# Set-up of a graph layer on eight cores: constants as columns, split products for two rows, another order on each engine

### What does this kernel compute?

```python
Wh = h @ W                                   # 8192 x 256
e = leaky(Wh @ a_src + (Wh @ a_dst).T)       # 8192 x 8192
attn = softmax(where(adj > 0, e, -9e15)); h_attn = attn @ Wh
B, C, dt = split(Wh @ W_bcdt + b_bcdt, 3)    # 128 columns each
ab = softmax(dt + A) * B @ abp_w + abp_b
h_part, z = split((Wh * ab) @ W_hz + b_hz, 2)
hs = (h_part * silu(z) + h_part * D) @ out_w + out_b
hs = hs * (1 + (C @ cp_w + cp_b))
g = sigmoid(silu(ln([h_attn, hs] @ g1_w)) @ g2_w)
out = ln(x + ln(g * h_attn + (1 - g) * hs + silu(ln(Wh @ fe1_w)) @ fe2_w))
```

### Which lines change?

The constants `cp_w`, `cp_b` and `D` come as columns of the one small table instead of four broadcast loads, and the columns C of W_bcdt come transposed as `wct`. The product of these columns with `cp_w` and the constant c0 are made on TensorE (`constants`) instead of VectorE (`c_weights` before). The s and c rows become split products. GpSimd makes the low parts of W_hz. The loads have a new order, with two chunks of x ahead of W_hz, and TensorE, ScalarE and VectorE have new orders; `out_part(0)` moves behind all of `hz(1, ...)` and is taken in pieces around the two extreme steps. At the seam, VectorE makes the second tile's weights and the first tile's low part ahead of the last two state steps.

```diff
-LOW_AT = {"W": ("low_v", 1), "W_bcdt": ("low_p", 1), "W_hz": ("low_v", 3)}
-
-
-JOBS = [("wh", 0), ("wd", 0), ("dt", 0), ("wh", 1), ("dt_turn", 0), ("dt", 1), ("b", 0), ("s", 0), ("dt_turn", 1), ("a_turn", 0), ("c", 0), ("b", 1), ("abp", 0),
-        ("a_turn", 1), ("s", 1), ("c", 1), ("hz0", 0), ("abp", 1), ("hz1", 0), ("hz2", 0), ("hz3", 0),
-        ("hz0", 1), ("hz1", 1), ("out", 0), ("hz2", 1), ("max", 0), ("hz3", 1), ("ext", 0), ("out", 1)]
+LOW_AT = {"W": ("low_v", 1), "W_bcdt": ("low_p", 1), "W_hz": ("low_p", 3)}
+
+
+JOBS = [("wh", 0), ("wd", 0), ("wh", 1), ("wc", 0), ("dt", 0), ("b", 0), ("dt_turn", 0), ("dt", 1), ("b", 1), ("s", 0), ("dt_turn", 1), ("a_turn", 0), ("c", 0),
+        ("abp", 0), ("s", 1), ("a_turn", 1), ("c", 1), ("abp", 1), ("hz0", 0), ("hz1", 0), ("hz2", 0), ("hz3", 0),
+        ("hz0", 1), ("hz1", 1), ("hz2", 1), ("hz3", 1), ("out", 0), ("max", 0), ("ext", 0), ("out", 1)]
...
-    rows = early("rows", [P, 2 * S])
-    cpw_row, bc_row = rows[:, 0:S], rows[:, S:2 * S]
+    wct = early("wct", [P, F])
     tiny = keep["tiny"]
-    cpb, D_col, c0, wc, cdot, in512, one = (tiny[:, a:b] for a, b in ((0, 1), (1, 2), (2, 3), (3, 5), (8, 9), (9, 10), (10, 11)))
+    c0, in512, one = (tiny[:, a:b] for a, b in ((2, 3), (9, 10), (10, 11)))
+    sc_hi, sc_lo = early("sc_hi", [P, 2 * FK], F32R), early("sc_lo", [P, 2 * FK], F32R)
...
         weight("W")
         xt(0)
+        sp.dma_start(col[:, :], d["columns"]).then_inc(sem["in_col"], 16)
+        sp.dma_start(wt_sb[:, :, :], d["wt"].rearrange("(k p) c -> p k c", p=P)).then_inc(sem["in_wt"], 16)
+        xt(1)
+        sp.dma_start(wct[:, :], d["wct"]).then_inc(sem["in_wct"], 16)
         weight("W_bcdt")
-        sp.dma_start(wt_sb[:, :, :], d["wt"].rearrange("(k p) c -> p k c", p=P)).then_inc(sem["in_wt"], 16)
-        sp.dma_start(col[:, :], d["columns"]).then_inc(sem["in_col"], 16)
-        xt(1)
+        scan(0)
+        scan(1)
+        sp.dma_start(abp_w[:, :], d["abp_w"]).then_inc(sem["in_abp_w"], 16)
         weight("W_hz")
-        for t, n in ((cpw_row, "cp_w"), (bc_row, "b_c"), (cpb, "cp_b"), (D_col, "D")):
-            sp.dma_start(t, d[n].partition_broadcast(P)).then_inc(sem["in_rows"], 16)
+        scan(2)
+        scan(3)
         weight("out_w")
-        sp.dma_start(abp_w[:, :], d["abp_w"]).then_inc(sem["in_abp_w"], 16)
-        for c in range(X_SLOTS):
-            scan(c)
         for c in range(X_SLOTS, TILES // SCAN):
...
+        for k in range(FK):
+            pool.wait_ge(sem["weight_hi"], HIGH_AT["W_hz"] + k)
+            nc.gpsimd.tensor_tensor(lo["W_hz"][:, k], raw["W_hz"][:, k], hi["W_hz"][:, k].bitcast(F32), ALU.subtract).then_inc(sem["low_p"], 1)
...
-        def spread(g, job, lhs, reader, signal):
-
-            pe.wait_ge(sem["wh"], g * FK + FK)
+        def constants():
+
+            pe.wait_ge(sem["in_wct"], 16)
+            out = bank(pe, "wc", 0, 0, "sc_lo", 2)
+            for k in range(FK):
+                nc.tensor.matmul(out[:, k:k + 1], wct[:, k * P:(k + 1) * P], column("cp_w"), start=True, stop=True)
+            nc.tensor.matmul(out[:, FK:FK + 1], column("b_bcdt", 1).broadcast_to([P, P]), column("cp_w"), start=True, stop=True).then_inc(sem["wc_mm"], 1)
+
+        def spread(g, job, at, reader, signal):
+
+            pe.wait_ge(sem["sc_lo"], at // FK + 1)
             out = bank(pe, job, g, 0, reader, g + 1)
             for k in range(FK):
-                last = nc.tensor.matmul(out, lhs(k).broadcast_to([P, P]), wh[:, g, k], start=(k == 0), stop=(k == FK - 1))
+                pe.wait_ge(sem["wh_hi"], g * FK + k + 1)
+                pe.wait_ge(sem["wh_lo"], g * FK + k + 1)
+                lhs_hi, lhs_lo = (t[:, at + k:at + k + 1].broadcast_to([P, P]) for t in (sc_hi, sc_lo))
+                nc.tensor.matmul(out, lhs_hi, wh_hi[:, g, k], start=(k == 0), stop=False)
+                nc.tensor.matmul(out, lhs_lo, wh_hi[:, g, k], start=False, stop=False)
+                last = nc.tensor.matmul(out, lhs_hi, wh_lo[:, g, k], start=False, stop=(k == FK - 1))
             last.then_inc(sem[signal], 1)
 
         def s_row(g):
-            spread(g, "s", lambda k: column("a_src", k), "s_bc", "s_mm")
+            spread(g, "s", 0, "s_bc", "s_mm")
 
         def c_row(g):
-            pe.wait_ge(sem["wc"], FK)
-            spread(g, "c", lambda k: wc[:, k:k + 1], "c1", "c_mm")
+            spread(g, "c", FK, "c1", "c_mm")
...
-        def out_part(g):
+        def out_part(g, upto):
             pe.wait_ge(sem["in_out_w"], 16)
-            out = [bank(pe, "out", g, b, "hs", g * FK + b + 1) for b in range(FK)]
-            for k in range(DK):
+            if out_made[g] == 0:
+                outs[g] = [bank(pe, "out", g, b, "hs", g * FK + b + 1) for b in range(FK)]
+            for k in range(out_made[g], upto):
                 pe.wait_ge(sem["u"], g * DK + k + 1)
                 for b in range(FK):
-                    last = nc.tensor.matmul(out[b], raw["out_w"][:, k, b * P:(b + 1) * P], sz[:, g, k], start=(k == 0), stop=(k == DK - 1))
+                    last = nc.tensor.matmul(outs[g][b], raw["out_w"][:, k, b * P:(b + 1) * P], sz[:, g, k], start=(k == 0), stop=(k == DK - 1))
                 last.then_inc(sem["out_mm"], 1)
+            out_made[g] = upto
...
-        project(0), wd_row(), dt(0), project(1), dt_turn(0), dt(1), b_part(0), s_row(0), dt_turn(1), a_turn(0), c_row(0), b_part(1), abp(0), a_turn(1)
-        s_row(1), c_row(1), hz(0, 0), abp(1), hz(0, 1), hz(0, 2), hz(0, 3)
-        hz(1, 0), hz(1, 1), out_part(0), hz(1, 2), turn_extremes(), hz(1, 3, (0,)), spread_extremes(), hz(1, 3, (1,)), out_part(1)
+        project(0), wd_row(), project(1), constants(), dt(0), b_part(0), dt_turn(0), dt(1), b_part(1), s_row(0), dt_turn(1), a_turn(0), c_row(0)
+        abp(0), s_row(1), a_turn(1), c_row(1), abp(1), hz(0, 0), hz(0, 1), hz(0, 2), hz(0, 3)
+        hz(1, 0), hz(1, 1), hz(1, 2), hz(1, 3), out_part(0, 1), turn_extremes(), out_part(0, 2), spread_extremes(), out_part(0, 4), out_part(1, 4)
...
-        high("W"), xt_high(0), high("W_bcdt"), wh_parts(0), xt_high(1)
-        act.wait_ge(sem["wd_mm"], 1)
-        nc.scalar.copy(wd[:, :], made("wd", 0)[:, 0:F]).then_inc(sem["wd"], 1)
-        high_part("W_hz", 0), dt_copy(0), wh_parts(1), high_part("W_hz", 1), softmax(0), dt_copy(1), b_copy(0), s_copy(0), softmax(1)
-        b_copy(1), c_copy(0), h0_high(0), s_copy(1), c_copy(1), h0_high(1)
+            nc.scalar.activation(sz[:, g, m], sz[:, g, m], ACT.Identity, bias=column("D")).then_inc(sem["sd"], 1)
+
+        def s_high():
+            act.wait_ge(sem["in_col"], 16)
+            nc.scalar.copy(sc_hi[:, 0:FK], col[:, COLUMN_AT["a_src"]:COLUMN_AT["a_src"] + FK]).then_inc(sem["sc_hi"], 1)
+
+        def c_high():
+            act.wait_ge(sem["wc_mm"], 1)
+            nc.scalar.copy(sc_hi[:, FK:2 * FK], made("wc", 0)[:, 0:FK]).then_inc(sem["sc_hi"], 1)
+
+        def wd_copy():
+            act.wait_ge(sem["wd_mm"], 1)
+            nc.scalar.copy(wd[:, :], made("wd", 0)[:, 0:F]).then_inc(sem["wd"], 1)
+
+        high("W"), xt_high(0), s_high(), xt_high(1), wh_parts(0), wd_copy(), high("W_bcdt"), wh_parts(1)
+        c_high(), dt_copy(0), b_copy(0), softmax(0), dt_copy(1), b_copy(1), softmax(1), high_part("W_hz", 0), s_copy(0), high_part("W_hz", 1)
+        c_copy(0), h0_high(0), s_copy(1), c_copy(1), h0_high(1)
...
-        def low_hz(k):
-            dve.wait_ge(sem["weight_hi"], HIGH_AT["W_hz"] + k)
-            nc.vector.tensor_tensor(lo["W_hz"][:, k], raw["W_hz"][:, k], hi["W_hz"][:, k].bitcast(F32), ALU.subtract).then_inc(sem["low_v"], 1)
-
         def dt_bias():
 
             dve.wait_ge(sem["in_col"], 16)
             nc.vector.tensor_tensor(dt_b[:, :], column("b_bcdt", 2), column("A"), ALU.add).then_inc(sem["c_consts"], 1)
 
+        def s_weights():
+
+            dve.wait_ge(sem["sc_hi"], 1)
+            nc.vector.tensor_tensor(sc_lo[:, 0:FK], col[:, COLUMN_AT["a_src"]:COLUMN_AT["a_src"] + FK], sc_hi[:, 0:FK].bitcast(F32), ALU.subtract).then_inc(sem["sc_lo"], 1)
+
         def c_weights():
 
-            dve.wait_ge(sem["in_rows"], 64)
-            stt(out=junk[:, 0, 0:S], in0=bc_row, scalar=1.0, in1=cpw_row, op0=ALU.mult, op1=ALU.mult, accum_out=cdot).then_inc(sem["c_consts"], 1)
-            dve.wait_ge(sem["c_consts"], 2)
-            nc.vector.tensor_scalar(c0, cdot, cpb, 1.0, ALU.add, ALU.add).then_inc(sem["c_consts"], 1)
-            dve.wait_ge(sem["in_W_bcdt"], 16)
-            for k in range(FK):
-                stt(out=junk[:, 1, k * S:(k + 1) * S], in0=raw["W_bcdt"][:, k, S:2 * S], scalar=1.0, in1=cpw_row, op0=ALU.mult, op1=ALU.mult,
-                    accum_out=wc[:, k:k + 1]).then_inc(sem["wc"], 1)
+            dve.wait_ge(sem["sc_hi"], 2)
+            nc.vector.tensor_scalar(c0, made("wc", 0)[:, FK:FK + 1], column("cp_b"), 1.0, ALU.add, ALU.add).then_inc(sem["c_consts"], 1)
```

(49 more changed lines are left out.)

### What did one profiled run look like?

One profiled execution on the slowest core, in us unless ns is written; L12 is line 12 of the kernel. 1 busy time (PEld: TensorE's weight loads), 2 busy tenths in 40 slices (PEclk: granted clock), 3 DMA queues, 4 the chain that ended last, 5 costly groups with the idle time before them and its releaser, 6 DMA issues.

```text
span 378.2 us, 6669 instructions; the slowest of 8 cores (369.7 to 378.2 us)
## 1 busy us (share of the span) xinstructions
PE 335.2 (89%) x2419; PEld 309.0 (82%) x2419; DVE 296.5 (78%) x531; ACT 219.6 (58%) x378; POOL 47.7 (13%) x57
## 2 busy tenths in 40 slices
PE   0939999979999999997999998999988999999830
PEld 0626575649999999997999898999988999999720
DVE  1356899769999999886999999999844245349996
ACT  3554372544645556846877775774356682597611
POOL 0100000000000000015000000000014114347642
PEclk9979999998999999998999999999999999999875
DMA  6895469807989999579999988970000000000002
GB/s 121 240 280 220 169 221 278 323 0 243 291 257 322 330 304 319 220 219 299 340 356 331 320 259 285 300 270 0 4 2 3 2 0 2 2 0 3 0 29 83
DMA packets 24485, 68.52 MB, mean 181 GB/s; under 512 B 2304, under 2 KB 15488, under 8 KB 19328
## 3 DMA queue, kind: packets, MB, share of 16 engines
q1 hardware_dynamic: 24448, 68.06, 55.5%
HBM read 67.00 MB, written 1.05 MB: 180 GB/s over the span
## 4 chain that ended last, share of the span: by engine, by line
PE 66%; DVE 15%; DMA 6%; issue 6%; SPq 2%; ACT 2%; POOL 2%; POOLq 0%; DVEq 0%; ACTq 0%
PE ps L746 14%; PE ps L743 12%; PE ps L742 11%; PE ps L128 7%; PE ps L129 6%; PE ps L130 6%; DVE ring_w_lo L844 4%; DVE ring_m L838 4%; PE ps L385 4%; DMA tiny<-D 3%; DMA ring_xt_slot<-xt_slices 3%; PE ps L331 2%; PE ps L1102 1%; DVE gate_num L1301 1%; DVE gate_bn L1278 1%
## 5 line engine op out<-in xcount | busy, mean ns | idle before, releaser
L742 PE MATMUL ps<-ring_g_hi,ring_w_hi 128*128 128x258 f32 x512 | 127.8, 286 | 2.6 <-ACT ring_w_hi L763 2.6
L743 PE MATMUL ps<-ring_g_lo,ring_w_hi 128*128 128x258 f32 x512 | 127.0, 285 | 0.0
L742 PEld LDWEIGHTS ps<-ring_g_hi,ring_w_hi 128*128 128x128 f32 x512 | 98.3, 192 | 3.0 <-issue 3.0
L743 PEld LDWEIGHTS ps<-ring_g_lo,ring_w_hi 128*128 128x128 f32 x512 | 98.6, 193 | 0.2 <-issue 0.2
L763 ACT ACTIVATE ring_w_hi<-ring_m 128x1024 fp32r<-128x1024 f32 x64 | 67.5, 1055 | 36.1 <-DVE ring_m L838 36.0
L838 DVE SCALAR_TENSOR_TENSOR ring_m<-he,q_all,ring_adj 128x1024 f32<-128x1024 f32 x64 | 82.5, 1289 | 1.9 <-ACT he L475 1.9
L844 DVE SCALAR_TENSOR_TENSOR ring_w_lo<-ring_m,ring_w_hi 128x1024 fp32r<-128x1024 f32 x64 | 78.9, 1232 | 6.0 <-ACT ring_w_hi L763 6.0
L746 PE MATMUL ps<-ring_g_hi,ring_w_lo 128*128 128x258 f32 x512 | 73.6, 287 | 4.7 <-DVE ring_w_lo L844 4.6
L746 PEld LDWEIGHTS ps<-ring_g_hi,ring_w_lo 128*128 128x128 f32 x512 | 66.7, 191 | 6.3 <-DVE ring_w_lo L844 6.3
L757 ACT ACTIVATE ring_g_hi<-ring_x_in,f_all 128x258 fp32r<-128x258 f32 x64 | 32.1, 503 | 26.1 <-PE ps L746 21.0
L851 DVE SCALAR_TENSOR_TENSOR ring_g_lo<-ring_x_in,f_all,ring_g_hi 128x258 fp32r<-128x258 f32 x64 | 31.9, 498 | 1.1 <-ACT ring_g_hi L757 1.1
(11 more groups left out here) (200 smaller groups left out, 595.2 us busy)
## 6 DMA issues: line engine op xcount, KB each, us to landing
ring_adj<-adj_chunks SPq DMA_DIRECT2D x32, 1024.0 KB, 8.2
early_x_sb<-x_chunks SPq DMA_DIRECT2D x8, 1024.0 KB, 11.6
ring_x_in<-x_chunks SPq DMA_DIRECT2D x32, 256.0 KB, 8.7
ring_xt_slot<-xt_slices SPq DMA_DIRECT2D x16, 512.0 KB, 9.2
early_xt_raw<-xt_own SPq DMA_DIRECT2D x4, 256.0 KB, 7.5
long_W_hz_raw<-W_hz SPq DMA_DIRECT2D x1, 1024.0 KB, 11.3
late_g_w_raw<-g_w SPq DMA_DIRECT2D x1, 1024.0 KB, 8.9
late_fe_w_raw<-fe_w SPq DMA_DIRECT2D x2, 512.0 KB, 16.2
```

The costliest lines, as they stand in the source:

```text
L742: nc.tensor.matmul(ps[:, s, 0:FE], w, g_hi[:, t % GR], start=begin, stop=False)
L743: nc.tensor.matmul(ps[:, s, 0:FE], w, g_lo[:, t % GR], start=False, stop=False)
```

### How long did it take before?

| | before |
|---|---|
| the profiled execution's own span, slowest core | 378.2 us |
| spans of the eight cores | 369.7 to 378.2 us |
| TensorE busy | 335.2 us, 89% |
| VectorE busy | 296.5 us, 78% |
| ScalarE busy | 219.6 us, 58% |
| GpSimd busy | 47.7 us, 13% |
| moved by DMA | 68.52 MB, mean 181 GB/s |

### What was expected?

TensorE was taken to set the set-up's pace from 26.4 us; 6.1 us idle, up to 1.7 clock, 1.4 rows and 1 to 2 seam, less about 1, made 9 to 10 us: 371 us expected, likely 366 to 377.

### Faster or slower?

New time over old: 0.9946, so faster.

| | before | after |
|---|---|---|
| median of 11 runs each | 378.28 us | 376.37 us |
| ratio of the undisturbed runs | | 0.9946, 95% interval 0.9926 to 0.9966 |
| profiled execution, slowest core | 378.2 us | 375.4 us |
| spans of the eight cores, mean | 373.3 us | 371.2 us |

The kernel is faster by half a per cent: 1.9 us between the medians, 2.0 us by the ratio, where 9 to 10 us were added up. Medians here include some runs with a lower clock on one die; the ratios leave those out.

A forecast was written before the change was run, and what follows sets the result against it.

The forecast's parts named there:

- TensorE's standing still: Set-up: TensorE idles 6.1 us while VectorE waits for the last small broadcast load; removing these loads gains all 6.1 us.
- the sum: Set-up and seam on TensorE: idle time, lower clock, s and c rows and seam, less about 1 us, make 9 to 10 us.
- Only about 1 us was set against the gains: Set-up on TensorE: tiny constant products and waits for the later-landing W_bcdt cost about 1 us.
- the low clock: Set-up after TensorE's idle time: some eight and a half pieces at 0.43 instead of 0.23 us; up to 1.7 us gained.
- The strongest way to the other side: Set-up: scores wait for x chunks and hold the state branch, GpSimd delivers W_hz low parts late; 384 us.
- VectorE must keep up: Set-up on VectorE: losing the 6.1 us wait and some work brings its extremes some 9 us earlier, covered by output products.
- 3.4 us of work that was to go: Set-up on VectorE: about 2.4 us of low parts of W_hz and about 1 us of constants go.
- 371 us: Whole kernel: expected time, likely between 366 and 377 us; faster by over 2% with a chance of 0.63.
- a row of s or c: Set-up on TensorE: four rows at 1.72 us become six pieces of 0.23 us, 1.38 us each; 1.4 us gained.
- waits of TensorE for the low part of W_bcdt: Set-up: W_bcdt lands later; its waits and the tiny constant products together cost about 1 us.
- the seam gave 2.3 us: Seam: the first tile's low part, made behind the state steps, held TensorE; 1 to 2 us to be gained.
- only shifted: Attention loop and last stage: both should only shift in time.

### Why the gain was 2 us and not 9

The main cause: the new set-up reached the state branch (its first `abp` product) 4.5 us earlier on the mean of the cores and gave all of it back before the attention loop, whose first product starts at 75.4 us after the change and 75.3 before. GpSimd's new work slowed VectorE just where `ab`, the input of the second group's `abp` product, stood queued, so TensorE stood still for 3.1 us on every core; a lower clock behind that stop and VectorE's extremes, no earlier than before, took the rest. Only the new order at the seam, where the attention loop begins, was left. With that order put back the kernel took 378.3 us, as before (ratio 1.000); with that order alone in the old kernel it took 375.6 us (ratio 0.992, against 0.995 for the whole change, with overlapping intervals).

Point by point:

- **TensorE's standing still was taken as 6.1 us, all of it to be gained.** Here the sum failed first, by its size. The row was right, but it is from the slowest core of one execution. The wait of VectorE for the small loads was 6.1, 0, 0.6, 2.8, 4.1, 0, 4.2 and 0 us on the eight cores, a mean of 2.2, and three cores had none of it; with only the seam's order changed in the old kernel it was 0 to 4.7 us, a mean of 2.1. TensorE's own wait for what stood behind it was 6.5 us on the slowest core and 3.1 us on the mean, and the change removed it. Nor does a short wait make a core fast: the core with 0.6 us of it took 375.0 us, because its loop, first low product to last, took 195.7 us where the mean is 192.1.
- **Only about 1 us was set against the gains, and the low clock was to be won back "if no other gap brings it back". Another gap did.** This step lost most, and the sum had no term for it. GpSimd's low parts of W_hz, 4.7 us, ran beside VectorE's low parts of h0, which took 3.4 instead of 1.3 us (h0 is the input of the W_hz products); `ab` of the second group stood behind them in VectorE's order; so TensorE stood still for 3.1 us on all eight cores. On six of them the granted clock then fell to the lower of its two levels for a while (on the profiled core its mean was 0.66 of full from 33 to 43 us, and four `abp` matmuls took 3.75 us in place of 1.95); on two it stayed at full. With GpSimd's work cut to 8 of 1,024 columns, the rest of these low parts left out, the stop was 1.0 us, the clock stayed at full on all cores and the kernel took 372.0 us (ratio to the old kernel 0.985, 0.978 to 0.992, clear of the 0.995 of the change). With `ab` moved ahead and GpSimd as it is, the stop vanished and it took 373.8 us (ratio 0.984, 0.974 to 0.995).
- **The strongest way to the other side** was put as scores that wait for their chunks of x while GpSimd delivers late. On no core did VectorE wait for a chunk or TensorE for the low parts of W_hz. GpSimd did its harm by running, not by being late.
- **"VectorE must keep up ... its extremes come some 9 us earlier too."** This failed as well. They came at 62.6 us before and 62.5 after, on the mean of the cores: VectorE was busy 44.4 us up to there in both kernels. 6.1 us of the 9 were the wait that is 2.2 on the mean, and of the 3.4 us of work that was to go, 3.2 went, but 2.1 us came back as slower low parts of h0 and 0.8 us as one more step ahead of the last score. Once the stop was removed the extremes were the next limit: with `ab` ahead, TensorE waited 1.9 to 2.0 us for them ahead of the second batch of output products, and on five cores its clock fell; with each score taken over half of its features besides, the wait was gone, the loop started at 70.0 instead of 73.9 us and the kernel took 370.3 us (ratio 0.979, 0.972 to 0.986).
- **The time.** 371 us was named from a median of 380.4 us in three runs; the eleven runs of the old kernel have 378.3. That the measured 376.4 us still lies between the 366 and 377 us named owes 2 us to this starting point, and is luck.
- **Smaller terms** held or nearly so: a row of s or c went from 1.72 to 1.38 us; waits of TensorE for the low part of W_bcdt, part of the 1 us set against the gain, were 0.6 to 0.8 us on four cores and none on the others; the seam gave 2.3 us, a little over the 1 to 2 that were put, and the loop (192.1 us from first to last low product, both times) and the last stage (101.1 and 101.3 us) only shifted.

The page "SBUF — State Buffer" of the Trainium skill says, under "Who interferes with whom", that a VectorE instruction with two inputs in SBUF contends with a GpSimd instruction that reads SBUF, and under "SBUF: two separate sides" that whichever starts first holds the shared port for its whole instruction. The traces agree with the first: the h0 multiply-adds, one of whose inputs lies in PSUM, took 1.40 us for two beside GpSimd and 1.40 without it, while the low parts, with two inputs in SBUF, took 3.40 against 1.29. A lock fits as well: the low parts finished 1.1 us after GpSimd did (35.1 and 34.0 us), whether they began at 31.7 or at 31.9 us. No run here varied which of the two came first, so that the first one holds the port is not shown.

What stays open: that `ab` ahead and GpSimd's work elsewhere would add up was not tried, and neither was a fit place for that work. Both ran into the same limit, extremes that come 32.2 us after the first `abp`, so the two together need not give more than either.

### What carries over to other kernels?

Before pricing a wait from the slowest core, read it on all cores: here some had none of it, and its mean was a third of its maximum. Work moved to an idle GpSimd was not free for VectorE where both read two SBUF operands; look at what VectorE does in that window, and above all at what is queued behind it there. And when one engine's gap is closed, price the next chain behind it at once (here the scores: with `ab` moved ahead TensorE was 3.9 us earlier at the output products and 1.5 us at the loop), because that sets how much of the gap comes back.

### What did the runs show of the hardware?

- A subtraction of 128x1024 fp32 values took 1.22 us on VectorE before and 2.37 us on GpSimd after (two in 4.74). The ratio is 1.94, and GpSimd's time includes its stretch beside VectorE. This agrees with the ratio of 1.96 that the page "GPSIMD Engine Reference" of the Trainium skill has for a `tensor_tensor` add of fp32 values, under "Elementwise — side-by-side cycle accounting".
- The same stop of 3.1 us was followed by a stretch at the lower granted clock on six of the eight cores and by none on two, in one execution (four `abp` matmuls took 3.75 us on the slowest core and 1.95 us on cores 2 and 5). A stop of 1.0 us in the same place was followed by none on all eight. A wait of 1.9 to 2.0 us in front of one small product was followed by one on five of eight; a wait of 1.2 to 1.3 us there by none.
- Before the change the last of the small loads reached its core late enough to hold VectorE for 6.1 us on one core and not at all on three others, with the same program and sizes. The first `abp` starts within 6.8 us on the eight cores before (29.8 to 36.6) and within 0.7 after (26.9 to 27.6), but the latter is luck in part: in four further profiles with the new loads the spread was 2.1 to 2.8 us, and in one with the old loads 5.0.
